# A two-layer graph attention kernel: layer 1's adjacency as bytes in pairs, and a held byte mask

## What was changed

Nodes are laid out in pairs: partition p of two neighbouring 128-row tiles holds rows 2p and 2p+1. GpSimd issues the adjacency loads, as DMAs that convert int32 to bytes, two of 1 MB (read) a chunk, into four slots, one for each chunk of a block. Two neighbouring bytes are taken as one 16-bit word, so that a transpose of 128 words moves 256 columns, and a unit needs four transposes, not eight. VectorE reads the mask as bytes with a step of two, its product in two halves of 512. GpSimd's byte mask of a unit waits for a new semaphore, `mask_go`, that VectorE raises as it begins the next unit's product. The first loads wait for the last quarter of `x`.

```diff
-        LOW = STAGE[:, :, :].bitcast(fp16).rearrange("p s (n w) -> p s n w", w=2)[:, :, :, 0]
-        AT = T[:, :, :, :].bitcast(fp16).rearrange("p a b (h i) -> p (a b) h i", h=2)
+        ADJ = STAGE[:, 1, :].bitcast(u8).rearrange("p (q c j) -> p q c j", q=QC, c=SUBS)
+        WORDS = ADJ.bitcast(fp16)
+        AT = T[:, :, :, :].bitcast(fp16).rearrange("p a b n -> p (a b) n")[:, :, 0:ROWS]
...
     # SyncE: x in the new order; no adjacency loads any more
-                sp.dma_start(XN[:, t, :], x.rearrange("(t p) f -> p t f", p=P)[:, t, :]).then_inc(x_in[k], 16)
+                sp.dma_start(twos(XN[:, t, :]), nodes(x[k * N // 4:(k + 1) * N // 4, :])).then_inc(x_in[k], 16)
-            def load(b, q):
-                src = adj[bass.ds(b * ROWS, ROWS), q * CHUNK:(q + 1) * CHUNK]
-                sp.dma_start(STAGE[:, q % 2, :].rearrange("p (c j) -> p c j", j=CHUNK),
-                             src.rearrange("(c p) j -> p c j", p=P)).then_inc(adj_in[q % 2], 16)
...
     # GpSimd
+            def load(b, q):
+                for c in range(0, SUBS, 2):
+                    src = adj[bass.ds(b * ROWS + c * P, 2 * P), q * CHUNK:(q + 1) * CHUNK]
+                    pool.dma_start(ADJ[:, q, c:c + 2, :], src.rearrange("(p w) j -> p w j", w=2))\
+                        .then_inc(adj_in[q], 16)
...
                     pool.wait_ge(w_ready, b * UN + u + 1)
+                    pool.wait_ge(mask_go, b * UN + u + 1)
...
                     pool.tensor_scalar(MK[:, q, i:i + 2 * ROWS], WM[:, u % 4, :].bitcast(i32), MASK_DOWN, 1.0,
                                        ALU.mult, ALU.mult).then_inc(mask_ready, 1)
+                    if u % UC == UC - 1 and not last:
+                        load(b + 1, q)
...
+            pool.wait_ge(x_in[3], 16)
+            for q in range(QC):
+                load(0, q)
...
     # VectorE
+                if not (first and u == 0):
+                    dve.sem_inc(mask_go, 1)
                 nc.vector.scalar_tensor_tensor(
-                    out=WM[:, u % 4, :], in0=R[u % 4], scalar=1.0,
-                    in1=AT[:, u % 4, :, :].bitcast(i16).rearrange("p h i -> p (h i)"),
+                    out=halves(WM[:, u % 4, :]), in0=halves(R[u % 4]), scalar=1.0,
+                    in1=AT[:, u % 4, :].bitcast(u8).rearrange("p (i h) -> p h i", h=2),
                     op0=ALU.max, op1=ALU.mult).then_inc(w_ready, 1)
...
     # TensorE
-                for h in range(2):
-                    for c in range(SUBS):
-                        j0 = c * CHUNK + (2 * (u % UC) + h) * P
-                        last = nc.tensor.transpose(AT[:, u % 4, h, c * P:(c + 1) * P],
-                                                   LOW[:, q % 2, j0:j0 + P], ident16[:, :])
+                j = u % UC * P
+                for c in range(SUBS):
+                    last = nc.tensor.transpose(AT[:, u % 4, c * P:(c + 1) * P], WORDS[:, q, c, j:j + P], ident16[:, :])
...
     # SyncE: the store of y
-                sp.dma_start(out[bass.ds(e * ROWS, ROWS), :].rearrange("(c p) f -> p c f", p=P),
-                             Y[:, :, :]).then_inc(out_done, 16)
+                sp.dma_start(nodes(out[bass.ds(e * ROWS, ROWS), :]), twos(Y[:, :, :])).then_inc(out_done, 16)
```

More of the change, by code:

```diff
@@ L156, in build, with nodes, twos @@
         RS = sb("rstd", [P, 3, SUBS], fp32)
+        def nodes(rows):
+            return rows.rearrange("(s p w) f -> p s (w f)", p=P, w=2)
+        def twos(tiles):
+            return tiles.rearrange("p (s w) f -> p s (w f)", w=2)
         XT = QK[:, 0:2, :].bitcast(fp32).rearrange("p a b -> p (a b)")
@@ L181, in build @@
         w_in, a_in, cv_in = sem("w_in"), sem("a_in"), sem("cv_in")
-        adj_in = [sem("adj_in0"), sem("adj_in1")]
+        adj_in = [sem(f"adj_in{q}") for q in range(QC)]
         consts, id0 = sem("consts"), sem("id0")
@@ L190, in build @@
         sx_part, sx_chain, sx_ready, mean_psum = sem("sx_part"), sem("sx_chain"), sem("sx_ready"), sem("mean_psum")
+        mask_go = sem("mask_go")
         t_ready, ratio_ready = sem("t_ready"), sem("ratio_ready")
@@ L534, in opening_sp @@
                         sp.dma_start(A2[:, :], a.rearrange("(k p) o -> p (k o)", p=P)).then_inc(a_in, 16)
-                        sp.dma_start(G[:, 0, :], cv.rearrange("(t p) -> p t", p=P)).then_inc(cv_in, 16)
-            def load(b, q):
-                src = adj[bass.ds(b * ROWS, ROWS), q * CHUNK:(q + 1) * CHUNK]
-                sp.dma_start(STAGE[:, q % 2, :].rearrange("p (c j) -> p c j", j=CHUNK),
-                             src.rearrange("(c p) j -> p c j", p=P)).then_inc(adj_in[q % 2], 16)
+                        sp.dma_start(G[:, 0, :].rearrange("p (s w) -> p s w", w=2), cv.rearrange("(s p w) -> p s w", p=P, w=2)).then_inc(cv_in, 16)
             def keep_edges(b, q):
@@ L547, in keep_edges @@
                     .then_inc(mask_out[q], 16)
-            def chunks(b, first):
+            sp.wait_ge(shifts_ready, 1)
+            flag.append(sp.value_load(FLAG[0:1, 0:1], min_val=0, max_val=1))
+            with sp.Fori(0, NB - 1) as b:
                 for q in range(QC):
[L551 to L564, removed]
+                    keep_edges(b, q)
+            keep_edges(NB - 1, 0)
             keep_edges(NB - 1, 1)
-            sp.wait_ge(t_ready, (NB * QC - 1) * UC)
             for q in range(QC):
@@ L590, in opening_pool, with edges @@
             pool.memset(WH[:, :, P + 2:P + 3], 1.0).then_inc(consts, 1)
-            def edges(b, behind):
+            def load(b, q):
[3 more added lines that the diff above has]
+                        .then_inc(adj_in[q], 16)
+            def edges(b, behind, last=False):
                 for u in range(UN):
@@ L611, in opening_pool @@
             edges(1, 1)
-            with pool.Fori(2, NB) as b:
+            with pool.Fori(2, NB - 1) as b:
                 edges(b, 2)
+            edges(NB - 1, 2, True)
             return flag[0]
@@ L767, in mean, with halves @@
                 dve.wait_ge(g_ready, 1)
+            def halves(ap):
+                return ap.rearrange("p (h i) -> p h i", h=2)
             def unit(b, u, first, parts):
@@ L890, in transposes @@
                 if u % UC == 0:
-                    pe.wait_ge(adj_in[q % 2], 16 * (b * (QC // 2) + q // 2 + 1))
+                    pe.wait_ge(adj_in[q], 32 * (b + 1))
                 if not (first and u < 4):
                     pe.wait_ge(w_ready, g - 3)
-                for h in range(2):
-                    for c in range(SUBS):
-                        j0 = c * CHUNK + (2 * (u % UC) + h) * P
-                        last = nc.tensor.transpose(AT[:, u % 4, h, c * P:(c + 1) * P],
-                                                   LOW[:, q % 2, j0:j0 + P], ident16[:, :])
+                j = u % UC * P
+                for c in range(SUBS):
+                    last = nc.tensor.transpose(AT[:, u % 4, c * P:(c + 1) * P], WORDS[:, q, c, j:j + P], ident16[:, :])
                 last.then_inc(t_ready, 1)
@@ L957, in opening_pe, with columns @@
             return flag[0]
+        def columns(t):
+            return slice(t // 2 * 2 * P + t % 2, (t // 2 + 1) * 2 * P, 2)
         def general_sp(sp):
@@ L967, in general_sp @@
                     sp.wait_ge(rows_free, e * SUBS + c + 1)
-                    sp.dma_start(AR, adj[bass.ds(e * ROWS + c * P, P), :]).then_inc(rows_in, 16)
+                    src = adj[bass.ds(e * ROWS + c // 2 * 2 * P, 2 * P), :].rearrange("(p w) j -> p w j", w=2)
+                    sp.dma_start(AR, src[:, c % 2, :]).then_inc(rows_in, 16)
             sp.wait_ge(wide_done, 2)
@@ L1053, in general_dve @@
                 dve.wait_ge(f2_psum, t + 1)
-                nc.vector.tensor_copy(F2B[:, t * P:(t + 1) * P], X[:, 3, 0:P]).then_inc(f2_copied, 1)
+                nc.vector.tensor_copy(F2B[:, columns(t)], X[:, 3, 0:P]).then_inc(f2_copied, 1)
             dve.wait_ge(f2_copied, NT)
@@ L1083, in general_pool @@
             with pool.Fori(0, NB - 1) as e:
-                pool.dma_start(XN[:, bass.ds(e * SUBS, SUBS), :],
-                               x[bass.ds(e * ROWS, ROWS), :].rearrange("(c p) f -> p c f", p=P))\
+                pool.dma_start(twos(XN[:, bass.ds(e * SUBS, SUBS), :]), nodes(x[bass.ds(e * ROWS, ROWS), :]))\
                     .then_inc(wide_in, 16)
@@ L1102, in rows @@
                                 last = nc.tensor.transpose(T[:, k // 2 % 2, k % 2, n * P:(n + 1) * P],
-                                                           PR[:, j * P:(j + 1) * P], ident[:, :])
+                                                           PR[:, columns(j)], ident[:, :])
                             last.then_inc(pt_psum, 1)
```

## What the kernel has to compute

```python
# layer 1 (in the kernel: the "opening"; fp32 sums)
Wh = h @ W
e = leaky_relu((Wh @ a1)[:, None] + (Wh @ a2)[None, :]) + 0.5 * cv[:, None]
att = softmax(where(adj > 0, e, -9e15), axis=1)
x1 = layernorm(h + elu(att @ Wh))

# layer 2 (fp16 high and low parts)
Qn, Kn = cos_normalize(x1 @ Wq.T), cos_normalize(x1 @ Wk.T)
att = softmax(where(adj > 0, Kn @ Qn.T, -9e15), axis=1)
prop = where(any edge, att @ x1, x1)
out = layernorm(x1 + 0.5 * prop + 0.5 * x1)
```

## Baseline

| what | value |
|---|---|
| time, median of three | 713.97 us |
| the profiled execution's own time | 714.25 us |
| its span in the trace | 712.6 us |
| TensorE busy, share of the span | 680.4 us, 95% |
| VectorE busy | 555.1 us, 78% |
| ScalarE busy | 519.8 us, 73% |
| GpSimd busy | 175.1 us, 25% |
| HBM read / written | 86.20 MB / 18.87 MB |

### Profiler output for the unedited kernel

How to read it: one execution, slowest core, us unless ns; L and a number is a source line. 1 busy time by engine, 2 the same in 40 slices (tenths; PEclk the granted TensorE clock), 3 DMA queues, 4 the chain that set the end, 5 groups by cost and what they waited for, 6 DMA issues and landing times.

```text
span 712.6 us, 14351 instructions
## 1 busy us (share of the span) xinstructions
PE 680.4 (95%) x4926; PEld 486.4 (68%) x4926; DVE 555.1 (78%) x958; ACT 519.8 (73%) x756; POOL 175.1 (25%) x166
## 2 busy tenths in 40 slices
PE   6899999999999999999799998999999999999992
PEld 5599999999999999999544443444444444444441
DVE  4675777879797988979487785988787877868784
ACT  2673746776756566676497987898888989888881
POOL 0154453454445454454200100001010100101010
PEclk9999999999999999999999999999999999999997
DMA  8558887778686887768010021212202111121001
GB/s 212 232 190 285 286 285 254 264 252 294 238 289 219 289 290 251 276 238 295 33 60 30 0 95 54 68 37 55 79 31 74 59 48 55 48 75 39 15 0 29
DMA packets 39348, 105.53 MB, mean 148 GB/s; under 512 B 6160, under 2 KB 14736, under 8 KB 39312
## 3 DMA queue, kind: packets, MB, share of 16 engines
q1 hardware_dynamic: 39312, 105.08, 42.7%
HBM read 86.20 MB, written 18.87 MB: 147 GB/s over the span
## 4 chain that ended last, share of the span: by engine, by line
PE 89%; ACT 4%; DVE 4%; issue 2%; DMA 1%; SPq 0%; POOL 0%; DVEq 0%; ACTq 0%; POOLq 0%
PE x_banks L914 33%; PE t_banks L897 8%; PE t_banks L1346 7%; PE t_banks L1348 7%; PE x_banks L1358 7%; PE x_banks L1357 7%; PE t_banks L1347 7%; PE x_banks L1356 7%; PE x_banks L289 2%; DMA x_rows<-in_x_dram 1%; DVE work L1260 1%; PE t_banks L850 1%; PE x_banks L298 1%; DVE work L1257 1%; ACT work L1171 1%
## 5 line engine op out<-in xcount | busy, mean ns | idle before, releaser
L914 PE MATMUL x_banks<-wh,work 128*128 128x129 f32 x2048 | 257.6, 280 | 1.2 <-ACT r_rows L631 1.2
L914 PEld LDWEIGHTS x_banks<-wh,work 128*128 128x128 f32 x2048 | 241.3, 194 | 1.4 <-ACT r_rows L631 1.3
L601 POOL TENSOR_SCALAR edges_out<-work 128x1024 uint8<-128x1024 int32 x128 | 137.6, 1075 | 185.4 <-DVE work L777 181.1
L515 ACT ACTIVATE t_banks<-stage 128x1024 f32<-128x1024 uint8 x128 | 131.6, 1028 | 6.5 <-PE t_banks L508 1.9
L777 DVE SCALAR_TENSOR_TENSOR work<-ratio_more,t_banks 128x1024 f32<-128x1024 f32 x64 | 77.8, 1219 | 30.3 <-ACT ratio_more L646 19.2
L1346 PE MATMUL t_banks<-qk_t 128*128 (+1 forms) x256 | 97.1, 379 | 3.8 <-ACT t_banks L515 2.5
L272 POOL TENSOR_TENSOR rstd<-rstd,minus_half 128x4 f32<-128x4 f32 x16 | 21.8, 1363 | 320.4 <-DVEq L1293 297.4
L1347 PE MATMUL t_banks<-qk_t 128*128 (+1 forms) x256 | 97.0, 379 | 0.0
L1348 PE MATMUL t_banks<-qk_t 128*128 (+1 forms) x256 | 97.0, 379 | 0.0
L1356 PE MATMUL x_banks<-work,v_parts 128*128 128x512 f16 x256 | 97.0, 379 | 0.0
L1357 PE MATMUL x_banks<-work,v_parts 128*128 128x512 f16 x256 | 97.0, 379 | 0.0
(11 more groups left out here) (133 smaller groups left out, 607.8 us busy)
## 6 DMA issues: line engine op xcount, KB each, us to landing
stage<-in_adj_dram SPq DMA_DIRECT2D x32, 2048.0 KB, 8.2
edges_t<-edges_out SPq DMA_DIRECT2D x32, 512.0 KB, 8.7
stage<-edges_t SPq DMA_DIRECT2D x32, 512.0 KB, 3.2
x_rows<-in_x_dram SPq DMA_DIRECT2D x4, 512.0 KB, 5.9
out_dram<-y SPq DMA_DIRECT2D x8, 256.0 KB, 2.3
w_ext<-in_L_gnn_W_dram SPq DMA_DIRECT2D x1, 64.0 KB, 1.8
w_raw<-in_L_gnn_Wq_dram SPq DMA_DIRECT2D x1, 64.0 KB, 2.1
w_raw<-in_L_gnn_Wk_dram SPq DMA_DIRECT2D x1, 64.0 KB, 1.8
```

Source lines behind the costliest of these rows:

```text
L914: last = nc.tensor.matmul(ACC[:, c, 0:P + 1], WM[:, u % 4, i:i + P], V0[:, jt, :], start=(jt == 0 and c % 2 == 0), stop=(jt == NT - 1), sk ...
```

## Forecast, written ahead of the run

Layer 1 was taken as bound by TensorE, with VectorE the next limit. 714.0 less 28.8 for transposes, plus 3 for hold-ups, less 1 for the opening, gave about 687 us; forecast 688, range 682 to 703.

## On the chip

Run time went down by 3.2%.

The changed kernel takes 692.39 us, the median of four runs (689.13 to 694.11), beside 714.15 us for the kernel before, whose fourth run took 716.53 us and so moved the median from 713.97. The ratio is 0.9683, with a 95% interval of 0.9639 to 0.9727: 22 us faster. The profiled execution took 694.11 us, with a span of 692.4 us against 712.6.

A forecast was written before the change was run, and what follows sets the result against it.

The forecast's parts named there:

- half the transposes: Layer 1, TensorE: four of eight transposes a unit go, 0.225 us a unit, 28.8 us over 128 units.
- VectorE as the next limit: Layer 1: after the change VectorE comes close to TensorE's 36.4 us a block and loses a little in dense finishing steps.
- holding GpSimd's byte mask until a product starts: Layer 1: moves GpSimd's work off VectorE's short operations, which shrink by half, some 2 to 3 us a block.
- about 35 us: Layer 1: VectorE's cost for a block of some 40 us at its present load, 31.6 of 36 us.
- two groups of four short operations: Layer 1, VectorE: 128x128 TENSOR_SCALARs averaging 476 and 535 ns, expected to shrink by half.
- 3 us for what still holds TensorE up: Over all blocks: 3 us charged for what VectorE and ratios still hold up.
- busy only 18 of 36 us: Layer 1, GpSimd: issuing the loads takes its time, but it is busy only 18 of 36 us.
- The opening: Kernel start: 1 us given back, as the adjacency no longer competes with x.
- The danger named, transfers that convert: Layer 1: converting loads costing 30% more engine time make it DMA-bound, kernel near 720 us; slower was given 0.13.

## Afterwards

### Why the prediction was right, and where it promised too much

The kernel went from 714.15 to 692.39 us; 688 us had been forecast, with a range of 682 to 703 (its sum, 714.0 less 28.8, plus 3, less 1, gives 687.2).

**The main cause: half the transposes on an engine that never waited.** TensorE was busy for 36.00 of 36 us, and a unit went from 0.45 + 1.84 to 0.22 + 1.84 us. With everything of the change in place but each transpose issued twice, a block took the old 39.59 us, and the kernel 0.9889 of before, where the whole change gives 0.9683. The halving so makes some 14.7 of the 22 us, net of what it cost in clock (below). This step of the forecast was right.

**VectorE as the next limit, and the hold.** The forecast said that VectorE would come close, and that holding GpSimd's byte mask until a product starts would shorten VectorE's short operations by 2 to 3 us a block. Over four whole blocks its busy time fell from 33.5 to 30.5 us a block, and with the hold alone on the kernel before to 31.2; so the size was right (the forecast's "about 35 us" before, scaled from two windows of 36 us, was 1.5 too high). The place was right only in part. Of the two groups of four short operations that were to shrink by half, in the changed kernel one lost 0.8 us a block (1.90 to 1.13) and the other 0.2 (2.14 to 1.91). Operations that the forecast had not named lost more: an addition over 128x512 elements 0.84 us (1.53 to 0.69) and two steps on 128x4 0.86 and 0.78 us (1.03 to 0.17, 1.11 to 0.33), while another group of four grew by 0.78 us (1.38 to 2.16), since held masks now lie over it. Without the hold a block took 38.18 us in place of 36.75 and the kernel 0.9814 of before: the halving gave then only 1.4 us of its 3.57 us a block. So the two parts need each other. On the kernel before, the hold alone left the block at 39.58 us and gained 4 us outside the loop; beside the halving it is worth 9.4 us.

**The term that was mis-sized: 3 us for what still holds TensorE up.** The time came out 4.4 us above the 688 forecast, 5.2 above the sum. In the profiled executions 28.5 us of transposes went (128 units at 0.223) and the span fell by 20.2 us, so the hold-ups, net of small gains, were 8.3 us. Three of them can be read:

- About 4.0 us in the loop: of five blocks four gained 2.83 us each and one 2.5, not 3.57. The forecast had seen GpSimd's extra work and passed it over as "busy only 18 of 36 us". It was not the load but its place. Two issues of 0.75 us stood ahead of one held mask, which then ran over four normalising operations of VectorE (1.67 us, in the last block 2.01, not 1.11), and TensorE waited once a block. With the same loads issued one unit later a block took 36.32 us, 0.43 us less, and the kernel 688.51 us, against 692.72 us for the unaltered change on the same chip. Some 0.3 us of a block's 0.74 stays; 0.2 of it was there even with no loads after the first block (36.23 us, where 3.57 less than before would be 36.01), where one group of sixteen sums took 2.04 us instead of 1.84, and its cause was not found.
- About 3.4 us of clock. Before, TensorE's clock stood at half for 3.41 us in the opening (around the first sums) and 3.41 us at the seam between the layers; after, for 6.83 us each, and a stretch at half loses half its length. In both places TensorE waits ahead of the fall. From 24 to 34 us it was busy for 7.0 us before and for 5.9 after: with fewer transposes to do it waits longer, 2.17 us for VectorE's first product where it had waited 1.27. That this is why the stretch doubled is an inference, but the other profiles go with it: all five with four transposes a unit show a wait of 2.16 or 2.17 us there and 6.8 us at half clock; the three with eight show 1.27 us and 3.4, 3.4 and 0 us at half. At the seam it is less clear: beside the same wait of 3.2 us the clock stood at half for 6.8 us in the changed kernel, for 3.4 with the loads issued one unit later, and not at all with no loads after the first block.
- About 1.1 us in the first five units, whose transposes lie before the first sums, where TensorE waits anyway (five times 0.223 us).

They make 8.5 us. What else happened in the opening and at the seam about cancels, and was not taken apart. So the 3 us, charged for what VectorE and the ratios hold up over all blocks, were 4.0 in the five blocks alone, and the clock and the first units had no term at all.

**The opening.** The forecast gave back 1 us, as x no longer competes with the adjacency. x did come sooner, though not its first part: TensorE's first transposes of it started at 6.01 us (5.97 before), but the third group, which had waited for x until 11.48, at 9.87. Of that, the first sums had only 0.64 us left (33.20, not 33.84).

**The danger named, transfers that convert, did not come.** Their engine time is 187 us for 64 loads, against an estimated 183 us for the plain ones, and 195 us at most in the other profiles. The share of the DMA engines rose from 0.75 to 0.81 of a window to 0.82 to 0.83, because the windows hold more units.

### What to carry to other kernels

When work is taken off a saturated engine, look at once at what the second engine does in the dense part of its cycle: here some two fifths of the gain, 9.4 of 22 us, existed only because a third engine's work was moved under a VectorE operation that it does not disturb. Work held back to run in a narrow slot must also stand first in its engine's queue at that moment; a low busy share says nothing about that, the order of the queue does. A stage's seams belong to the sum too: two of the altered kernels gained over 3 us there through waits and the clock, while their loops kept the old pace.

### What the runs showed of the hardware

- A 128x1024 product in fp32 with its second input in PSUM took 1214 to 1219 ns on average in every kernel, whether that input was 16-bit words or bytes with a step of two, and whether or not a GpSimd instruction ran beside it.
- An issue of a converting 1 MB load (256 KB written) holds GpSimd for 0.72 us.
- The stretches at half clock in the opening and at the seam were 3.4 or 6.8 us long in the profiles. Between executions of one program the mean clock differed: four runs of the changed kernel were 694.11 and 693.46 us with a mean clock of 0.984, and 689.13 and 691.32 us with 0.988 and 0.989. Most of its scatter, wider than the 0.5 us of the kernel with later loads, goes with the clock, but not all: the run at 0.989 took 2.2 us longer than the one at 0.988.
